# Two unused products ahead of each turned state in the second and third chunk, with all engines' tasks in a new order

**Trace summary.** One profiled execution on the slowest core, in us unless ns is written; L12 is line 12 of the kernel. 1 busy time (PEld: TensorE's weight loads), 2 busy tenths in 40 slices (PEclk: granted clock), 3 DMA queues, 4 the chain that ended last, 5 costly groups with the idle time before them and its releaser, 6 DMA issues. The chain is left out here.

```text
span 1302.8 us, 19383 instructions
## 1 busy us (share of the span) xinstructions
PE 1099.5 (84%) x5420; PEld 734.3 (56%) x5420; DVE 1109.0 (85%) x1563; ACT 864.2 (66%) x1663; POOL 909.4 (70%) x793
## 2 busy tenths in 40 slices
PE   8998657865787987799989989988889889998982
PEld 4467544544555754576566646655656656764641
DVE  4899999998897999989988999999889878921657
ACT  4868585586748876798569857985598557552330
POOL 2576866678778887798778877978778887643211
PEclk9999877885888999999898989989999899999996
DMA  6585131214213432343242324242422453426998
GB/s 214 180 292 185 40 105 44 57 34 152 80 63 114 133 107 60 118 140 124 94 124 97 107 92 141 94 128 88 141 83 73 149 156 105 127 78 194 332 368 295
DMA packets 98848, 172.91 MB, mean 133 GB/s; under 512 B 22817, under 2 KB 31009, under 8 KB 97721
## 3 DMA queue, kind: packets, MB, share of 16 engines
q1 hardware_dynamic: 86104, 133.26, 32.6%
q0 software_dynamic: 12640, 38.42, 7.7%
HBM read 114.50 MB, written 60.81 MB: 135 GB/s over the span
## 5 line engine op out<-in xcount | busy, mean ns | idle before, releaser
L1257 POOL TENSOR_TENSOR DB<-DU,BR 128x1024 f32<-128x1024 f32 x222 | 522.9, 2363 | 129.9 <-DVE H L1687 111.2
L1475 ACT ACTIVATE pb<-DELP,AN 128x512 f32<-128x512 f32 x448 | 306.3, 686 | 126.7 <-DVE H L1687 121.9
L1712 DVE SCALAR_TENSOR_TENSOR ACC<-pb,CTM,ACC 128x512 f32<-128x512 f32 x512 | 374.3, 732 | 18.1 <-PE pb L2024 17.8
L2024 PE MATMUL pb<-ID,H 128*128 128x128 f32 x2048 | 320.9, 291 | 75.0 <-DVE ACC L1712 51.5
L2024 PEld LDWEIGHTS pb<-ID,H 128*128 128x128 f32 x2048 | 252.2, 149 | 179.6 <-issue 69.5
L1687 DVE TENSOR_TENSOR_SCAN H<-pb,DB 128x512 f32<-128x512 f32 x256 | 311.5, 1218 | 34.4 <-ACT pb L1475 21.3
L1687 DVE TENSOR_TENSOR_SCAN H<-pb,ST,DB 128x512 f32<-128x512 f32 x192 | 245.2, 1277 | 9.3 <-ACT pb L1475 6.2
L1242 POOL DMA_INDIRECT ydr<-YO,SCR x78 | 82.1, 1053 | 127.3 <-ACT YO L1557 105.3
L1692 DVE TENSOR_TENSOR_SCAN H<-pb,ST,DB 128x256 f32<-128x256 f32 x128 | 88.6, 735 | 7.7 <-POOL DB L1263 4.3
L2097 PE MATMUL pb<-WU,XTS 128*128 x312 | 92.3, 420 | 0.0
L2122 PE MATMUL pb<-WD,GT 128*128 x156 | 91.2, 668 | 0.0
(11 more groups left out here) (253 smaller groups left out, 1731.5 us busy)
## 6 DMA issues: line engine op xcount, KB each, us to landing
BR<-bscr SPq DMA_DIRECT2D x112, 256.0 KB
XS<-xdr SPq DMA_DIRECT2D x78, 256.0 KB
DU<-ydr SPq DMA_DIRECT2D x64, 256.0 KB, 3.9
ACC<-in_x SPq DMA_DIRECT2D x16, 512.0 KB, 3.9
DU<-in_x SPq DMA_DIRECT2D x7, 1024.0 KB, 6.3
x1s<-ACC SPq DMA_DIRECT2D x24, 256.0 KB, 2.1
DELP<-x1s SPq DMA_DIRECT2D x24, 256.0 KB
out<-DELP SPq DMA_DIRECT2D x24, 256.0 KB
```

The lines of the kernel that those rows point to most:

```text
L1257: eng.tensor_tensor(DB[:, i % NDB:i % NDB + 2], DU[:, c % 2, r:r + 2], BR[:, n % 2:n % 2 + 1].to_broadcast([128, 2, CT]), ALU.mult).then_i ...
L1475: eng.activation(DA[i % NDA][:], DEL[:, c % 2, r], ACT.Exp, scale=AN[:, r, n:n + 1]).then_inc(S["da"], 1)
L1712: eng.scalar_tensor_tensor(out=acc, in0=banks[bank_of["flip", c, n, r]][:], scalar=1.0 if n < 0 else CTM[:, c % 2, j, st:st + 1], in1=acc, ...
L2024: t = eng.transpose(b[:, dt * 128:dt * 128 + 128], src[:, dt, r * 128:r * 128 + 128], ID[:])
```

**Timings so far.**

| what | value |
|---|---|
| median of 3 runs | 1310.92 us (1307.18 to 1314.1) |
| the profiled execution's own time | 1304.65 us |
| its span | 1302.8 us |
| TensorE busy | 1099.5 us (84%), mean granted clock 0.92 |
| VectorE busy | 1109.0 us (85%) |
| ScalarE busy | 864.2 us (66%) |
| GpSimd busy | 909.4 us (70%) |

**Task.**

```python
# x: [4, 1024, 512]; mod = silu(c) @ wmod gives six rows per batch
h = layernorm(x) * (1 + ca) + sa
x = x + ga * ssm(h)                       # state-space layer
h = layernorm(x) * (1 + cb) + sb
x = x + gb * moe(h)                       # top 2 of 8 experts

def ssm(x):                               # 16 states for each of 512 channels
    u = causal depthwise conv of 4 taps (x)
    dt, Bm, Cm = split(u @ xproj.T)
    delta = softplus(dt @ dtproj.T + b)
    dA, dBu = exp(delta * A), delta * Bm * u
    h[t] = dA[t] * h[t-1] + dBu[t]        # scan over time
    y[t] = sum over n of h[t, :, n] * Cm[t, n]
    return y + u * D_skip
```

**Patch.** Ahead of each `flip` of chunks 1 and 2 TensorE makes two 128x128 fp32 products of the identity with itself, into the bank that the transposes then write over; nothing reads them. A chunk has 64 flips of states and four of the skip path, so these are 2 x 68 x 2 = 272 products. Nearly every entry of `PLACES` has a new number, so the tasks around the slots come in a new order on all engines, and nearly every entry of `BANKS` is new. The arithmetic that leads to the output is the same.

```diff
 PLACES = {
-        "del": (-4, -3, 1406, 1418, 1430, 1613, 3832, 3838, 3844, 3862, 5939, 5946, 5966, 5973, 8049, 8055, 8074, 8080, 10095,
+        "del": (-4, -3, 1781, 1790, 1799, 1817, 3955, 3961, 3979, 3985, 6005, 6014, 6041, 6072, 8053, 8062, 8089, 8120, 10101,
...
-        "gbk": (533,),
+        "gbk": (-30,),
...
-        "rk": (3477, 5227, 7593, 9384, 11300, 13225, 14756, 14961, 15802, 16875),
+        "rk": (3731, 5350, 7400, 9484, 11659, 13514, 14833, 14982, 16368, 16866),
...
-        "e3": (3349, 5135, 7566, 9359, 11286, 13263, 14812, 15029, 15925, 16843),
+        "e3": (3733, 5391, 7253, 9493, 11723, 13381, 14901, 15061, 16473, 16942),
...
-        "out": (17463, 17499, 17553, 17616, 17622, 17646, 17688, 17763, 17786, 17842, 17923, 17986, 18076, 18154, 18233, 18288,
+        "out": (17554, 17590, 17644, 17676, 17720, 17739, 17784, 17837, 17881, 17941, 17988, 18077, 18171, 18220, 18285, 18350,
...
 BANKS = {
-    "tr": "52453452222266642224426264366446",
+    "tr": "52453555333666236334422664446333",
-    "rowz": "66",
+    "rowz": "62",
...
-WARM = {"begin": 32, "proj": 4, "slot": 4}
+WARM = {"begin": 32, "proj": 4, "slot": 4, "flip": 2}
+WARMED = (1, 2)
...
                     b = work_bank(eng, task)
                     src = U if n < 0 else H[:, (c * NS + n) % NH]
+                    for _ in range(WARM["flip"] if c in WARMED else 0):
+                        eng.matmul(b[:, 0:128], ID[:], ID[:], start=True, stop=True)
                     for dt in range(4):
                         t = eng.transpose(b[:, dt * 128:dt * 128 + 128], src[:, dt, r * 128:r * 128 + 128], ID[:])
                     t.then_inc(S["flip"], 1)
```

More of the change, by code:

```diff
@@ L38 @@
 PLACES = {
-        "del": (-4, -3, 1406, 1418, 1430, 1613, 3832, 3838, 3844, 3862, 5939, 5946, 5966, 5973, 8049, 8055, 8074, 8080, 10095,
[5 rows of a table removed]
-        "gbt": (182,),
-        "gbm": (495,),
-        "gbk": (533,),
[L48 to L57, removed]
@@ L58 @@
-        "rt": (406, 433),
-        "mod": (400, 432),
-        "ldw": (427, 434, 541, 699, 850, 1022, 1181, 1344),
[6 rows of a table removed]
-        "skx": (174, 176, 178, 180),
+        "del": (-4, -3, 1781, 1790, 1799, 1817, 3955, 3961, 3979, 3985, 6005, 6014, 6041, 6072, 8053, 8062, 8089, 8120, 10101,
[5 rows of a table added]
+        "gbt": (174,),
+        "gbm": (1,),
+        "gbk": (-30,),
+        "gbb": (1452,),
+        "gbe": (1465,),
+        "gbs": (1532,),
+        "bdh": (236,),
+        "bdl": (264,),
+        "gbl": (1584, 1591, 17803, 18338),
@@ L68 @@
+        "dg2": (0,),
+        "rowz": (260, 302),
+        "rowy": (266, 271, 277, 306, 311, 316),
+        "rcq": (250, 348),
+        "rt": (905, 977),
+        "mod": (894, 1008),
+        "ldw": (412, 427, 518, 683, 840, 999, 1157, 1323),
[6 rows of a table added]
+        "skx": (176, 178, 180, 182),
         "skp": (184, 186, 188, 190),
         "skc": (78, 88, 115, 147),
-        "flip_": (2154, 2162, 2170, 2173, 4202, 4210, 4218, 4221, 6244, 6254, 6257, 6270, 8298, 8307, 8309, 8318, 10350, 10352,
-        10361, 10363, 12392, 12400, 12406, 12410, 14441, 14451, 14453, 14462),
@@ L72 @@
[L72 to L77, removed]
@@ L78 @@
-        8304, 10356, 10409, 10414, 10418, 12332, 12343, 12368, 12405),
-        "rsa": (402, 2235, 4559, 6414, 8391, 10443, 12499),
-        "pad": (349, 2061, 4633, 6291, 8390, 10426, 12576),
[6 rows of a table removed]
[L87 to L90, removed]
[6 rows of a table removed]
@@ L97 @@
[L97 to L109, removed]
[12 rows of a table removed]
[L122 to L125, removed]
@@ L126 @@
-        "nmf": (2315, 2443, 4350, 4500, 6411, 6621, 8461, 8654, 10465, 10764, 12513, 12685, 14575, 14752, 15678, 16574),
-        "fsu": (2283, 2294, 2859, 2870, 4335, 4344, 4587, 4598, 6388, 6412, 6987, 6998, 8535, 8554, 8845, 8876, 10580, 10643,
-        10923, 10934, 12491, 12502, 12779, 12790, 14540, 14551, 14697, 14705, 15600, 15606, 16514, 16546),
-        "frs": (2379, 2955, 4375, 4680, 6470, 7052, 8599, 8973, 10708, 11014, 12558, 12870, 14613, 14804, 15705, 16630),
-        "fxn": (2380, 2391, 2936, 2956, 4396, 4407, 4663, 4689, 6476, 6487, 7030, 7052, 8588, 8599, 8947, 8954, 10700, 10711,
@@ L131 @@
-        10995, 11002, 12527, 12539, 12850, 12858, 14581, 14587, 14731, 14740, 15626, 15633, 16580, 16591),
-        "x1s": (2248, 2330, 2422, 2434, 4242, 4336, 4441, 4496, 6351, 6401, 6584, 6622, 8396, 8451, 8514, 8549, 10385, 10468,
-        10514, 10550, 12466, 12534, 12600, 12692),
-        "ftr": (2456, 2487, 2995, 3033, 4455, 4472, 4723, 4761, 6671, 6705, 7177, 7281, 8647, 8667, 9048, 9097, 10793, 10828,
-        11088, 11101, 12601, 12633, 12946, 12949, 14604, 14614, 14770, 14772, 15689, 15691, 16718, 16725),
@@ L136 @@
-        "fev": (2449, 2479, 2993, 3025, 4437, 4463, 4722, 4757, 6672, 6706, 7156, 7280, 8651, 8687, 9044, 9099, 10795, 10830,
[77 rows of a table removed]
-        "yst": (6223, 6362, 6484, 6603, 6676, 6795, 6868, 8379, 8404, 8576, 8656, 8719, 8840, 9101, 9165, 10308, 10322, 10455,
[12 rows of a table removed]
-        "fin": (17513, 17548, 17602, 17634, 17657, 17695, 17734, 17813, 17848, 17904, 17982, 18048, 18126, 18204, 18282, 18336,
-        18413, 18491, 18556, 18621, 18713, 18765, 18830, 18895, 18934, 18986, 19025, 19064, 19104, 19143, 19182, 19221),
@@ L229 @@
-        "out": (17463, 17499, 17553, 17616, 17622, 17646, 17688, 17763, 17786, 17842, 17923, 17986, 18076, 18154, 18233, 18288,
[5 rows of a table removed]
+        "flip_": (2154, 2162, 2166, 2173, 4202, 4210, 4214, 4221, 6250, 6257, 6261, 6264, 8293, 8300, 8310, 8313, 10342, 10344,
+        10356, 10361, 12398, 12404, 12411, 12412, 14439, 14448, 14454, 14457),
+        "acc_": (2169, 2182, 2185, 2191, 4217, 4230, 4233, 4239, 6277, 6280, 6285, 6287, 8326, 8328, 8332, 8335, 10373, 10375,
+        10381, 10383, 12421, 12424, 12428, 12431, 14470, 14472, 14477, 14479),
@@ new lines @@
+        "sta": (49, 175, 209, 296, 2059, 2070, 2092, 2103, 4017, 4025, 4044, 4055, 6060, 6071, 6093, 6136, 8112, 8145, 8172, 8183,
+        10160, 10189, 10225, 10233, 12334, 12341, 12364, 12401),
+        "nma": (330, 2190, 4309, 6333, 8386, 10209, 12477),
+        "stb": (307, 314, 329, 339, 2158, 2168, 2187, 2198, 4284, 4304, 4331, 4406, 6315, 6323, 6328, 6333, 8369, 8374, 8380,
+        8395, 10262, 10288, 10316, 10346, 12460, 12468, 12473, 12496),
+        "rsa": (399, 2241, 4493, 6414, 8459, 10426, 12550),
@@ new lines @@
+        "pad": (333, 2016, 4574, 6334, 8384, 10504, 12513),
[6 rows of a table added]
+        "ldxp": (811, 2669, 5136, 7492, 9525, 11148, 13318),
+        "cpe": (584, 773, 938, 1157, 2378, 2472, 2792, 2888, 4968, 5160, 5288, 5357, 6885, 7207, 7335, 7500, 9034, 9221, 9390,
+        9512, 10507, 10757, 10954, 11238, 13322, 13479, 13573, 13640),
+        "cpq": (590, 596, 602, 780, 787, 794, 944, 949, 955, 1164, 1171, 1178, 2384, 2389, 2395, 2478, 2484, 2490, 2798, 2804,
[6 rows of a table added]
+        "bcp": (1074, 3050, 5450, 7560, 9573, 11305, 13655),
@@ new lines @@
+        "bcq": (1079, 1084, 1231, 3056, 3061, 3067, 5456, 5461, 5467, 7566, 7572, 7578, 9577, 9581, 9585, 11310, 11315, 11320,
+        13657, 13660, 13662),
+        "bct": (1261, 3082, 5517, 7599, 9613, 11344, 13738),
+        "ct": (1300, 3123, 5529, 7590, 9608, 11417, 13713),
+        "ctm": (1298, 3121, 5557, 7606, 9630, 11413, 13751),
+        "dtp": (1325, 3408, 5549, 7603, 9615, 11435, 13735),
+        "dtq": (1330, 1335, 1340, 3412, 3416, 3420, 5554, 5559, 5564, 7607, 7610, 7613, 9620, 9624, 9628, 11440, 11446, 11451,
@@ new lines @@
+        13741, 13748, 13754),
+        "dts": (1364, 3441, 5617, 7658, 9683, 11468, 13787),
+        "dtr": (1385, 3606, 5622, 7638, 9681, 11484, 13809),
+        "dtt": (1400, 3609, 5656, 7675, 9709, 11513, 13816),
+        "lddt": (1271, 3010, 5526, 7613, 9640, 11345, 13697),
[12 rows of a table added]
+        "ldx": (1952, 3998, 6044, 8104, 10152, 12202),
+        "hc": (2699, 7499, 11147),
+        "fst": (2215, 2257, 2410, 2418, 4236, 4279, 4395, 4470, 6284, 6349, 6646, 6676, 8332, 8407, 8745, 8785, 10408, 10449,
+        10544, 10611, 12434, 12531, 12852, 12879, 14486, 14521, 14537, 14556, 15564, 15596, 16547, 16559),
@@ new lines @@
+        "nmf": (2315, 2507, 4365, 4570, 6411, 6746, 8480, 8862, 10502, 10699, 12565, 12941, 14584, 14680, 15698, 16666),
+        "fsu": (2293, 2325, 3029, 3054, 4342, 4368, 4692, 4725, 6383, 6422, 6774, 6804, 8461, 8468, 8907, 8918, 10488, 10512,
+        11220, 11245, 12553, 12562, 12952, 12976, 14543, 14549, 14737, 14745, 15633, 15669, 16578, 16591),
+        "frs": (2383, 3093, 4421, 4813, 6476, 6856, 8520, 8976, 10576, 11285, 12624, 13062, 14645, 14838, 15765, 16699),
+        "fxn": (2358, 2385, 3087, 3096, 4433, 4460, 4792, 4817, 6457, 6477, 6833, 6841, 8536, 8565, 8969, 8978, 10572, 10602,
@@ new lines @@
+        11279, 11311, 12618, 12633, 13043, 13050, 14573, 14583, 14797, 14808, 15722, 15729, 16646, 16658),
```

(58 more changed lines are left out.)

**Effect.** The kernel now needs 1.0% less time.

| | before | after |
|---|---|---|
| median | 1310.94 us (1307.18 to 1314.1) | 1294.07 us (1291.92 to 1300.89) |
| ratio, 95% interval | 1 | 0.9897 (0.987 to 0.9925) |
| the profiled execution: time, span | 1304.65, 1302.8 us | 1292.56, 1290.8 us |
| VectorE busy, idle (span less busy) | 1109.0, 193.8 us | 1108.6, 182.2 us |
| TensorE busy, mean granted clock | 1099.5 us, 0.92 | 1121.4 us, 0.953 |

The changed kernel is about 1% faster, 16.9 us by the medians. VectorE does the same work; it idles 11.6 us less, and that is nearly all of the 12.0 us between the two spans. The profiled execution of before lies 6 us under its median, so the two traces show some 5 us less than the medians, and a few us of a stage can be spread between executions.

What follows compares the result with a forecast made beforehand. VectorE was taken to set the pace in the second and third chunk, with at most 16.2 us to win. The sum was 1311 - 7 (waits on TensorE) + 2 (last part) = 1306 us, range 1291 to 1324.

Steps and rivals of the forecast that it cites:

- The bound: Second and third chunk: VectorE sets the pace, busy 243.8 of 260 us, so at most 16.2 us can be won.
- The products' cost: Second and third chunk: 272 products add about 78 us to TensorE, at 287 ns each, mostly falling into its 76 us idle.
- the share of waits on TensorE: VectorE's waits for TensorE's transposes from 60 to 420 us: the products give back 7 of 10.2 us.
- The clock: Second and third chunk: the busier TensorE may hold its clock near 0.94, not 0.79, shrinking old work from 184 to 155 us.
- the new order as zero: In the chunks the new order of tasks removes no work, so it was counted as zero us.
- The last part: Last part of the kernel: output tasks stand later against the slots, counted as +2 us.
- The other side: Convolution and router bursts: TensorE becomes full, flips come late, VectorE waits for banks; about 1325 us; chance of slower 0.27.

**Why the prediction was right about the side, and wrong about the cause.**

The prediction gave 1306 us with a range of 1291 to 1324 and 0.40 for faster. The time is 1294.07 us: in the range, and faster.

- **The bound.** It said that VectorE sets the pace in the second and third chunk and that at most its 16.2 us of idle time from 130 to 390 us could be won. That was right in kind: the idle time there fell to 7.2 us, VectorE's busy time over the whole kernel stayed at 1109 us, and the gain is idle time of VectorE. But that window doesn't hold the two chunks. They run from 168 to 432 us, and there VectorE idled 264.4 - 241.75 = 22.7 us; in the changed kernel it idled 8.1 us in them.
- **The products' cost.** It said that 272 products, about 78 us of TensorE, fall into idle time. Right: they kept TensorE busy for 93.0 us, a little more than forecast, yet its busy time from 130 to 390 us rose only from 183.9 to 219.9 us, while the same 48 matmuls of the convolution there went from 28.7 to 21.9 us at the better clock. VectorE was held up for turned states (the transposes of the scan's results) by 0.2 us in all from 60 to 420 us. That 78 comes near 93 is partly luck: it took the mean of one transpose record, 287 ns, but such records overlap (507 of them kept TensorE busy for 78.5 us, 155 ns each), and a product leaves two records (544 for the 272), 171 ns each.
- **The failed step: "the share of waits on TensorE: I take 7 of the 10.2 us" for the products.** The clock did rise as said, from 0.79 to 0.95. The time did not follow. Without the products, in the new order, the kernel took 1294.07 us, just what it takes with them. With the products in the old order it took 1312.5 us, ratio 1.0027 (1.0004 to 1.0051). Of the 10.2 us, 3.5 lie in the first chunk, ahead of 168 us, where no product stands. Of the other 6.7 us the products alone took 2.9, and the two chunks got 3.7 us shorter; but the next 32 slots (a slot is one scan of VectorE) got 4.2 us longer, with 3.6 us of waits for TensorE and ScalarE where there had been none. In the new order it was the same in small: the products made the two chunks 2.5 us shorter and the fourth 2.0 us longer. So the term measured zero: no gain at all in the old order, and none in the new one to within some 6 us (an estimate from the two intervals).
- **The other failed step: the new order as zero.** "The new order removes no work" is true and does not make it zero. The new order with its banks, without any product, took the kernel to a ratio of 0.9897 (0.9859 to 0.9934). **This is the main cause of the measured outcome: the new order, not the products.** Two wrong terms, minus 7 for what was zero and zero for what was about minus 15, left a sum on the right side by luck. Places and banks were always changed together, so that their shares are not known.
- **Where the order wins.** The clearest part lies in the second and third chunk. There VectorE idled 22.7 us before, and with the new order alone 250.9 - 240.3 = 10.6 us: its waits for ScalarE fell from 10.6 to 4.9 us, those for turned states from 6.7 to 2.1. The clock was nearly as low in the second chunk (0.81 against 0.79). In the third it was 0.87 against 0.78, but that is not what won the time: the old order with the products had 0.97 there and took 133.8 us, where the new order alone took 127.7 (before: 136.2). A kernel with the new order only up to slot 172 (two thirds through the third chunk), where no task changes sides, and the old one behind took 1301.26 us, ratio 0.994 (0.9913 to 0.9968); its mirror took 1308.55 us, ratio 0.9993 (0.9973 to 1.0012). So of the 15 us some 9 are won by slot 172 and kept. The fourth chunk is longer in the new order (136.1 us against 128.0), so a part is given back and won again later, and that later part is not won when the old order stands ahead of it.
- **How it wins.** VectorE has next to no slack and each engine takes its tasks in the order of its list. An engine that makes something for VectorE stands now and then behind a burst: ScalarE made no exponential for 7.3 us around two table loads, a logarithm and two evictions, and VectorE idled 4.63 us. Single tasks are not the whole of it: with three groups of tasks moved by hand out of the way of three such waits, the kernel took 1309.61 us (ratio 1.0006, 0.9982 to 1.0031) and these two chunks again took 264.4 us. There the waits for ScalarE were halved and the others grew by as much; TensorE, for one, waited for the evictions and was late by 4.09 us itself. Which placements of the new order make the difference has not been isolated, so how the order wins is only in part shown.
- **The last part.** The new order was taken as 2 us worse there. From the last scan to the end the changed kernel took 169.3 us against 168.5. Over all the traces that part took 168.5 to 172.1 us with the old order in it and 169.0 to 173.0 with the new one. So the traces show no such cost; whether there is one smaller than this spread stays open.
- **The other side**, a TensorE too full with the products, did not come: in the old order they cost 0 to half a per cent, far from the 1325 us named for it (its own terms, 7.8 us twice, give about 1327, beyond the end of the range).

A few us between the medians (16.9) and the traces (12.0) can't be located, because the profiled execution of before was a quick one.

**What to carry to other kernels.**

A better clock, or a faster engine, is worth only what the pacing engine's waits on it are worth after the next wait has been met: look for the time in the stage that follows, too. In a kernel that is one list of tasks for several in-order engines, an order that "removes no work" is a change in its own right: undo it alone before the other half of the change gets the credit. Single waits are not to be summed as gains; moving the tasks in front of three of them left the sum of the waits as it was (21.2 us in place of 21.3).

**What the runs showed of the hardware that was not expected.**

With 272 unused products in two chunks the granted clock there went from 0.79 to 0.95, but the order of the tasks alone moved it in the third chunk as well, from 0.78 to 0.87, with nearly the same matmuls (478 against 490 in the stretch). With the products in the second chunk only, the third had 0.91 against 0.87 with none. That is no effect that lasts: 20 records of products reach into the third chunk's first 15 us, its first 21 us had 0.89 against 0.68, and from there on the two kernels had 0.84 against 0.86 and then 0.97 against 0.94.
